# Attention's sums of exponentials leave GpSimd, one key tile of 16 goes to TensorE, and the quantization units are spread anew

**Profiler page.** The page is one execution under the profiler, slowest core; times in us unless marked ns, Lnnn a source line. Parts: engine busy times, 40 slices in busy tenths (PEclk is TensorE's granted clock), DMA queues, the critical chain, the costliest instruction groups (busy, mean ns, idle before and its releaser), DMA issues.

```text
span 3866.4 us, 33054 instructions; the slowest of 8 cores (3844.4 to 3866.4 us)
## 1 busy us (share of the span) xinstructions
PE 3296.8 (85%) x9464; PEld 1329.6 (34%) x9464; DVE 2507.5 (65%) x2298; ACT 1061.6 (27%) x1168; POOL 946.8 (24%) x446
## 2 busy tenths in 40 slices
PE   3628787887898999999996888998698899998699
PEld 1213333333232323333232333443243344443244
DVE  4617887343899999999986998579400117379500
ACT  1325555301454555555551001110000011110000
POOL 5112212111344555554441221002211000001211
PEclk7769999999899999999998999999899899999899
DMA  5342323332322122122106544221243322221242
GB/s 156 94 128 85 93 82 93 120 133 79 115 93 99 69 101 101 58 81 100 39 9 215 185 153 130 71 77 51 84 125 130 109 76 77 78 77 49 69 139 89
DMA packets 221031, 377.85 MB, mean 98 GB/s; under 512 B 81332, under 2 KB 104884, under 8 KB 213176
## 3 DMA queue, kind: packets, MB, share of 16 engines
q1 hardware_dynamic: 220856, 375.74, 30.5%
HBM read 252.20 MB, written 123.48 MB: 97 GB/s over the span
## 4 chain that ended last, share of the span: by engine, by line
PE 49%; DVE 25%; issue 14%; DMA 5%; SPq 3%; ACT 2%; POOL 2%; DVEq 1%; ACTq 0%; POOLq 0%
PE psA L1569 13%; PE psA L1610 9%; PE psB L1274 7%; PE psA L1237 5%; PE psB L1569 3%; PE psB L1610 3%; PE psB L1237 2%; PE psA L621 2%; DVE esum L1327 2%; DVE hs L225 2%; DVE hs L240 1%; SPq L381 1%; DVE H L246 1%; DVE hs L234 1%; PE psA L595 1%
## 5 line engine op out<-in xcount | busy, mean ns | idle before, releaser
L1569 PE MATMUL psA<-xq,gring 128*128 128x512 f32 x1936 | 861.5, 602 | 104.5 <-DVE G L1713 60.1
L1569 PEld LDWEIGHTS psA<-xq,gring 128*128 128x128 f32 x1936 | 373.6, 194 | 582.0 <-issue 582.0
L1327 DVE TENSOR_TENSOR esum<-esum,E 128x1024 f32<-128x1024 f32 x288 | 473.3, 1643 | 35.3 <-ACT E L1304 28.9
L1274 PE MATMUL psB<-E,V 128*64 128x512 f32 x2048 | 484.0, 605 | 5.6 <-DMA V<-v_sp 5.6
L1304 ACT ACTIVATE E<-psA,small 128x1024 f32<-128x1024 f32 x341 | 363.2, 1111 | 388.8 <-PE psA L1237 367.3
L595 PE MATMUL psA<-x,wring 128*128 128x512 f32 x672 | 324.8, 640 | 131.9 <-ACT zX L811 95.9
L1237 PE MATMUL psA<-Q,K 64*128 64x512 f32 x1364 | 343.5, 619 | 1.0 <-DVE vo L1021 1.0
L1327 POOL TENSOR_TENSOR esum_p<-esum_p,E 128x1024 f32<-128x1024 f32 x96 | 268.7, 2799 | 284.3 <-ACT E L1304 282.3
L1610 PE MATMUL psA<-H,dring 128*128 128x512 f32 x440 | 201.3, 615 | 86.8 <-DVE H L266 66.1
L1274 PEld LDWEIGHTS psB<-E,V 128*64 128x64 f32 x2048 | 135.3, 138 | 335.8 <-issue 335.8
L595 PEld LDWEIGHTS psA<-x,wring 128*128 128x128 f32 x672 | 136.8, 207 | 320.2 <-issue 320.2
(11 more groups left out here) (226 smaller groups left out, 4214.8 us busy)
## 6 DMA issues: line engine op xcount, KB each, us to landing
gring<-wgu_d SPq DMA_DIRECT2D x308, 256.0 KB, 2.7
dring<-wd_d SPq DMA_DIRECT2D x56, 704.0 KB, 5.2
wqb_x<-wgu SPq DMA_DIRECT2D x18, 1024.0 KB, 4.9
wgu_d<-wqb_x SPq DMA_DIRECT2D x36, 512.0 KB, 3.6
wqd_x<-wd SPq DMA_DIRECT2D x10, 1024.0 KB, 4.8
wgu_d<-wqb_s SPq DMA_DIRECT2D x18, 512.0 KB, 4.4
x<-x_fm SPq DMA_DIRECT2D x8, 1024.0 KB, 16.9
zt<-zt SPq DMA_DIRECT2D x16, 512.0 KB, 4.1
```

The source lines that it names most:

```text
L1274: ins = e.matmul(bank(6 + i % 2)[par * 64:(par + 1) * 64, :], V[:, t * 128 + par * 64:t * 128 + (par + 1) * 64], E[:, par * 512:(par + 1) ...
L1327: e.tensor_tensor(bufs[i % 2], bufs[i % 2], E, A.add).then_inc(*s.inc(name, i, t))
L1569: ins = e.matmul(bank(3 * w + BANK_OF[P]), gring[b % 16][:, kt * 128:(kt + 1) * 128], xq_blk(xb)[:, kt * 512:(kt + 1) * 512], start=(kt == ...
```

**Old kernel.**

- median of 3 runs: 3892.11 us (3871.97 to 3912.47)
- the profiled execution, its own time: 3867.96 us
- its span on the slowest core: 3866.4 us
- busy: TensorE (PE), VectorE (DVE), ScalarE (ACT), GpSimd (POOL): 3296.8, 2507.5, 1061.6, 946.8 us
- PE waiting in the projections for ACT: L595 <- zX L811, L595 <- zY L811: 95.9 us, 31.7 us
- PE waiting for esum in attention: L1258 psB, L1258 psA <- DVE esum L1327: 45.1 us, 28.5 us
- PE waiting in gate and up: L1569 <- DVE G L1713, <- DMA gring, <- DMA xq: 60.1, 28.1, 16.3 us
- PE waiting at the start of down: L1610 <- DVE H L266, <- DVE H L1724: 66.1 us, 20.7 us

**Task.**

```python
x = L0_attn_x                                   # [8, 2048, 1024], f32
xn = layernorm(x)
Q = poincare_fully_connected(xn, z_q, b_q, 1.0) # x @ (z / |z|), then arcsinh, sinh and a norm
K = poincare_fully_connected(xn, z_k, b_k, 1.0)
V = xn @ w_v.T + b_v                            # 16 heads of 64
probs = softmax(einsum('bhqd,bhkd->bhqk', Qh, Kh) / 8)
att = einsum('bhqk,bhkd->bhqd', probs, Vh)
# blocks of 16 along the last dim: scale = max|x|/6, values rounded to the FP4 grid, times scale
q4 = fp4_quant_dequant
gate, y = q4(xn) @ q4(w_gate).T, q4(xn) @ q4(w_up).T       # I = 2816
out = x + att + q4(silu(gate) * y) @ q4(w_down).T
```

**Modification.**

- `sums`: the sum over the keys no longer has a GpSimd part. VectorE adds tiles 0 to 14 (14 adds for each iteration instead of 10); tile 15 goes to TensorE directly. Four products, each on 32 columns of the array, write four rows groups of one bank, and a further product with `pick` (0 and 1) spreads and adds them; ScalarE copies between the two.
- Block sums of weight units in attention (`wgu_sum`) and of the down weights (`wd_sum`) go from GpSimd to VectorE, as 4 more steps of a unit (`sums_steps`). Those of H (`h_sum`) go to VectorE as well.
- Units: 16 instead of 24 of xn in the projections; 5 instead of 4 of weights in V, now in two buffers; in attention 17 of weights and 4 of the down weights, none of xn; 8 of the down weights in gate and up of c = 0; 8 units of xn (128x1024, `xqc`) in down of c = 0.
- Down begins with four products that need no block sums of H (three before), and 12 loads of gate weights for c = 1 are issued during down of c = 0.

```diff
-POOL_TILES = (1, 4, 7, 10, 13)
-DVE_TILES = tuple(t for t in range(NTILE) if t not in POOL_TILES)
-NE = 14
-XU_A = 24
-WU_V = 4
-FILL = 8
+PE_TILES = (15,)
+DVE_TILES = tuple(t for t in range(NTILE) if t not in PE_TILES)
+NE = 16
+XU_A = 16
+WU_V = 5
+FILL = 5
...
-    XW = [("w", u) for u in range(WU_V, 22)]
-    B_UNITS = [("x", 0), ("x", 1)] + XW
+    ND_C = 8
+    B_UNITS = [("w", u) for u in range(WU_V, 22)] + D_UNITS[ND_C:]
+    B_STEPS = [22 if unit[:2] == ("d", 2) else 20 for unit in B_UNITS]
+    B_TILES = NITER * NTILE - 20
...
+    def sums_steps(e, key, a, b, c, d, s1, s2, s4):
+        e.wait_ge(*s.at("quant", key, "done"))
+        e.tensor_tensor(s1, c, d, A.add).then_inc(*s.inc("dsum", key, "S1"))
+        yield
+        e.wait_ge(*s.at("dsum", key, "S1"))
+        e.tensor_tensor(s2, s1, a, A.subtract).then_inc(*s.inc("dsum", key, "S2"))
+        yield
+        e.tensor_tensor(c, a, c, A.subtract).then_inc(*s.inc("dsum", key, "S3"))
+        yield
+        e.wait_ge(*s.at("dsum", key, "S2"))
+        e.tensor_tensor(s4, b, s2, A.subtract).then_inc(*s.inc("dsum", key, "S4"))
+        yield
...
-                elif n > NIT and ((n - NIT - 1) * 9 + k) % 7 < 3:
-                    pump(vsteps, 5)
+                elif n == NIT + 1:
+                    pump(vsteps, 2 if k < 8 else 0)
+                elif n > NIT + 1 and (n, k) != (NIT + 2, 0):
+                    pump(vsteps, 4)
...
         def sums(n, i):
             free_bank(n)
+            es = esum[i % 2]
+            last = Et[(i * NTILE + PE_TILES[0]) % NE]
+            e.wait_ge(*s.at("exp", i, PE_TILES[0]))
             e.wait_ge(*s.at("esum", i, DVE_TILES[-1]))
-            e.wait_ge(*s.at("esum_p", i, POOL_TILES[-1]))
-            for part, es in enumerate((esum[i % 2], psum_[i % 2])):
-                for par in range(2):
-                    ins = e.matmul(bank(2 * (n % 3))[par * 64:(par + 1) * 64, :], ones[:, 0:64],
-                                   es[:, par * 512:(par + 1) * 512], start=(part == 0), stop=(part == 1))
-            ins.then_inc(*s.inc("sums", i))
+            for j in range(4):
+                e.matmul(bank(2 * (n % 3))[32 * j:32 * j + 32, :], ones[:, 0:32],
+                         (last, es)[j // 2][:, (j % 2) * 512:(j % 2 + 1) * 512], start=True, stop=True
+                         ).then_inc(*(s.inc("sums", i) if j == 3 else s.inc("sums", i, j)))
+
+        def spread(n, i):
+            e.wait_ge(*s.at("rsum", i, "copy"))
+            e.matmul(bank(2 * (n % 3) + 1), pick, rr[i % 2], start=True, stop=True).then_inc(*s.inc("spread", i))
...
-                want = (i * NTILE + t + 1) * 2 // 3
+                want = (i * NTILE + t + 1) * sum(B_STEPS) // B_TILES
                 pump(steps, want - done)
...
-        k = 0
-        for i in range(NITER):
-            for t in range(NTILE):
-                if t in POOL_TILES:
-                    esum_add(e, "esum_p", psum_, POOL_TILES, i, t)
-                if ch == 1 and t == 5 and hp < 7:
-                    q_scale(e, hp + 1)
+        for hp in range(1, 8):
+            q_scale(e, hp)
...
+                if c == 0:
+                    for b in {24: range(5), 25: range(5, 10), 26: range(10, 12)}.get(n - 1, ()):
+                        load_gate(e, 1, b)
...
-            for idx in range(3):
+            for idx in range(4):
                 down(c, idx, range(10))
-            for idx in range(3):
+            for idx in range(4):
                 down(c, idx, range(10, 11))
...
-                fill(i, 5 if c == 0 and i < 6 else 4)
+                fill(i, 4)
...
-            h_sums(c, 3)
-            for st in range(3):
+            for st in range(4):
+                for T in (T3, T2):
+                    h_sum(e, c, st, T)
+            for st in range(4):
                 h_sum(e, c, st, T1)
+            for st in range(4):
+                h_sum(e, c, st, T4)
+            csteps = xqc_steps(e) if c == 0 else iter(())
...
+                if n in XQC_AT:
+                    pump(csteps, 8)
```

More of the change, by code:

```diff
@@ L272, in pump @@
                 return
-    XW = [("w", u) for u in range(WU_V, 22)]
-    B_UNITS = [("x", 0), ("x", 1)] + XW
-    B_LAST = {("w", u): k for k, (kind, u) in enumerate(B_UNITS) if kind == "w"}
     D_UNITS = [("d", 0, P) for P in range(4)] + [("d", 1, P) for P in range(4)] + \
               [("d", 2, 0), ("d", 3, 0), ("d", 2, 1), ("d", 3, 1)]
+    ND_C = 8
+    B_UNITS = [("w", u) for u in range(WU_V, 22)] + D_UNITS[ND_C:]
+    B_LAST = {unit: k for k, unit in enumerate(B_UNITS)}
+    B_STEPS = [22 if unit[:2] == ("d", 2) else 20 for unit in B_UNITS]
+    B_TILES = NITER * NTILE - 20
     def grid8(x):
@@ L299, in wqv_steps @@
                 e.wait_ge(*s.at(f"spill{1}{0}", 2 * NIT - 1))
-            yield from quant(e, ("w", u), grid8(wqv["x"]), wqv["m"], wqv["a"], [16], 2)
+            yield from quant(e, ("w", u), grid8(wqv[b]["x"]), wqv_m, wqv_a, [16], 2)
+    def sums_steps(e, key, a, b, c, d, s1, s2, s4):
[10 more added lines that the diff above has]
+        yield
@@ new lines, in unit_steps @@
+    def unit_steps(e, unit, bufs, M, small_):
+        x, sm = bufs["x"], bufs["s"]
+        if unit[0] == "w":
+            n, X, masks, parts, x4, s3 = 1, grid8(x), [16], 2, x, sm
+        else:
+            pairs, w, _ = unit_shape(unit)
+            n = len(pairs)
+            X, masks, parts = {0: (grid8(x), [16], 2), 1: (grid8(x), [16], 2),
+                               2: (x.rearrange("p (g j w) -> p g j w", g=4, j=4), [1, 2], 2),
+                               3: (x[:, 0:1024].rearrange("p (g j w) -> p g j w", g=4, j=2), [1, 2, 4], 1)}[unit[1]]
+            x4, s3 = x[:, 0:n * 4 * w], sm[:, 0:n * 3 * w]
+        x4, s3 = x4.rearrange("p (i b n) -> p i b n", i=n, b=4), s3.rearrange("p (i b n) -> p i b n", i=n, b=3)
+        yield from quant(e, unit, X, M, small_, masks, parts)
+        yield from sums_steps(e, unit, *(x4[:, :, i, :] for i in range(4)), *(s3[:, :, i, :] for i in (1, 0, 2)))
@@ L302, in wqb_steps @@
     def wqb_steps(e):
         for k, unit in enumerate(B_UNITS):
-            x = wqb[k % 3]["x"]
             e.wait_ge(*s.at(f"wqb_in{k % 3}", k))
[L306 to L309, removed]
+            yield from unit_steps(e, unit, wqb[k % 3], wqb_m, wqb_a)
     def wqd_steps(e):
-        for k, unit in enumerate(D_UNITS):
-            _, st, P = unit
-            x = wqd[k % 2]["x"]
+        for k, unit in enumerate(D_UNITS[:ND_C]):
@@ L315, in wqd_steps @@
             e.wait_ge(*s.at(f"wqd_in{k % 2}", k))
[L316 to L322, removed]
+            yield from unit_steps(e, unit, wqd[k % 2], hm, hs)
@@ L324, in program, with xqc_steps @@
+    def xqc_steps(e):
+        for u in range(8):
+            e.wait_ge(*s.at("xqc_in", u))
+            yield from quant(e, ("xqc", u), xqc.rearrange("p (g j w) -> p g j w", g=2, j=8), xqc_m, xqc_s, [16], 2)
     H3 = H.rearrange("p (t w) -> p t w", w=1024)
@@ L543, in stage1_sync @@
                     load_wqv(e, 0)
[L544 to L548, removed]
+                if (vi, slot) in WQV_AT:
+                    u = WQV_AT.index((vi, slot))
+                    store_wgu(e, u, wqv[wqv_buf(u)], f"wq_out{wqv_buf(u)}", "v", u)
+                    if u + 2 < WU_V:
+                        load_wqv(e, u + 2)
                 spill_v(e, 2 * NIT + 2 * vi + w, q)
             if vi == 1:
+                load_wqv(e, 1)
                 load_pair(e, 0)
@@ L1176, in load_wqb @@
             e.wait_ge(*s.at(f"wqb_out{k % 3}", k - 3))
[L1177 to L1180, removed]
+        if unit[0] == "w":
+            e.dma_start(out=x, in_=dram["wgu"][unit[1]]).then_inc(*s.dma(f"wqb_in{k % 3}", k))
         else:
-            e.dma_start(out=x, in_=dram["wgu"][unit[1]]).then_inc(*s.dma(f"wqb_in{k % 3}", k))
+            load_wd(e, unit, x, f"wqb_in{k % 3}", k)
     def store_wqb(e, k):
         unit = B_UNITS[k]
[L1186 to L1194, removed]
+        if unit[0] == "w":
+            store_wgu(e, unit[1], wqb[k % 3], f"wqb_out{k % 3}", k)
         else:
-            store_wgu(e, unit[1], bufs, f"wqb_out{k % 3}", k)
+            store_wd(e, unit, wqb[k % 3], f"wqb_out{k % 3}", k)
     def attn_sync(e):
@@ L1201, in attn_sync @@
             load_wqb(e, k)
-        k = 3
+        k, last = 3, len(B_UNITS) - 3
+        e.wait_ge(*s.at("wq_out0", "v", 4))
+        e.wait_ge(*s.at("wq_out1", "v", 3))
         for b in range(6):
@@ L1212, in attn_sync @@
                     store_att(e, i - 1)
-                while k < len(B_UNITS) and unit_at(k - 3) + 5 <= i * NTILE + t:
+                while k < len(B_UNITS) and unit_at(k - 3) + 3 <= i * NTILE + t:
                     load_wqb(e, k)
                     k += 1
-        for j in range(len(B_UNITS) - 3, len(B_UNITS)):
+                while last < len(B_UNITS) and unit_at(last) + 3 <= i * NTILE + t:
+                    store_wqb(e, last)
+                    last += 1
+        for j in range(last, len(B_UNITS)):
```

(106 more changed lines are left out.)

146 lines of the change are left out of this document (71 added, 75 removed).

**Estimate beforehand.** Attention was taken to be bound by VectorE. Gains of 20 (attention), 35 (gate and up), 30 (down), 10 (start of c = 1), 15 (projections) and none in V sum to 110 us, 100 kept: 3,792 us, between 3,715 and 3,885.

**Effect.** Change in run time: -7.3%.

The changed kernel is faster: the ratio to the kernel before is 0.9275, with a 95% interval of 0.9179 to 0.9371. Its two quickest runs took 3604.92 and 3605.68 us, those of before 3871.97 to 3912.47 us. The two others (3738.98 and 3859.98 us), and some of the experiments' runs, were lengthened by a lower TensorE clock on one die and are left out of what follows, where a profile of such a run is read on the cores of the other die.

What follows compares the result with a forecast made beforehand.

Steps and rivals of the forecast that it cites:

- the side: Whole kernel: faster by over 1% at chance 0.77, within 1% at 0.14, slower by over 1% at 0.09.
- the term: Attention: VectorE's instructions shorten without GpSimd's adds, an iteration goes from 34.2 to 33.4 us, a gain of some 20 us.
- the old limit: Attention: bound by VectorE, busy for 417.93 of 430 us, against 400.88 for TensorE.
- 35 forecast: Gate and up of c = 0: four units fewer take about 60 us off VectorE, worth 35 us.
- 15 forecast: Projections: 8 units fewer, about 70 us of VectorE, meet 66 us of TensorE idle in 400, worth 15 us.
- Mostly behind ScalarE: Projections: where TensorE's 66 us of idle time in 400 were said to lie, so only 15 us gained.
- forecast nothing: V: with a fifth unit, no gain.
- forecast 40: Down: faster quantization, a fourth product and first products without sums, 30 us; start of c = 1: earlier gate loads, 10 us.
- The way to the slower side: Attention: adds stay at 1.5 us or above, stretching it by 90 us; with stalls in V and down, 3,920 us.

**Why the prediction was wrong: the side was right, the gain less than half of what was measured.**

**The main cause.** TensorE waited for VectorE, and VectorE was relieved wherever that was so: in attention GpSimd's adds no longer stand in its way, and in gate and up and in the projections it has fewer units. In the changed kernel, five unused GpSimd adds an iteration lengthen attention from 1,038 to 1,248 us and the kernel from 3,605 to about 3,801 us; with three of four GpSimd adds left out of the kernel before, its attention falls from between 1,108 and 1,122 us to between 1,037 and 1,043. So attention could take over GpSimd's adds and block sums, hold 21 units instead of 20, and still become 84 us shorter. That room let four down units leave gate and up, where VectorE was full. The eight units of xn that left the projections went elsewhere, into down of c = 0, where VectorE had been busy for 83 of 333 us. Put back alone, four down units lengthen gate and up by 88 us, and eight units of xn the projections by 49 us.

**Attention: the mechanism was right, the term mis-sized (20 us forecast, 83.6 measured).** The forecast took VectorE's adds at 1.22 us and its one-operand steps at 0.69 us once GpSimd is quiet; the adds took 1.228 us on average, and the two kinds of one-operand steps 0.684 and 0.799. It then added up durations to 32.4 us of VectorE for an iteration, divided by 97%, and let VectorE set a pace of 33.4 us. Measured were 986.9 / 32 = 30.8 us of VectorE and 32 us for the iteration. The step that failed is that sum, and the pace taken from it. A duration in the trace is longer than an instruction's share of the engine: adds of 1.22 us begin 1.13 to 1.14 us after one another,

```profile
1200.02 1.22 DVE L1395 TENSOR_TENSOR esum<-esum,E 128x1024 f32<-128x1024 f32 x1
1201.15 1.22 DVE L262 TENSOR_TENSOR wqb_x<-wqb_x,wqb_m 128x1024 f32<-128x1024 f32 x1
1202.29 1.22 DVE L1395 TENSOR_TENSOR esum<-esum,E 128x1024 f32<-128x1024 f32 x1
1203.42 1.22 DVE L265 TENSOR_TENSOR wqb_x<-wqb_x,wqb_m 128x1024 f32<-128x1024 f32 x1
```

(VectorE's instructions in the changed kernel: start us, duration us.) Count times mean over all of VectorE's lines in attention gives 1,052 us, or 32.9 an iteration, while the engine was busy for 986.9: 2.0 us an iteration, 0.07 for each of its 29 instructions, are counted twice in a sum of durations. By the Trainium skill, "Perfetto Trace Analysis", section "Optimizing Scalar/DVE Operations", a profiled latency is longer than the time for which the engine is busy, as the write acknowledgement overlaps with the next instruction; the trace agrees in the overlap, 0.08 us between successive adds, and does not show what it consists of.

And VectorE no longer set the pace. It was busy for 99% and 95% of two stretches of 480 and 500 us that make up most of attention, but TensorE, at 99% busy and a clock of 0.99 to 1.00, waited only 20 us for it in all; and with three of four GpSimd adds left out of the kernel before VectorE was busy for only 84% and attention took the same 1,039 us. Dividing by 97% carried the old limit over into a stage with a new one. The forecast that TensorE's sums cost what they did was off by little: with the spreading product they keep it busy for 105 us instead of 84, and TensorE in all of attention for 1017.7 instead of 1025.2. The rate is worth 32 x 2.2 = 70 us. Most of the rest is at the seam to gate and up: TensorE had waited 16.3 us there for the load of xq, which was issued at 2055.5 us, after the last stores of attention's units and 4 us after the last product of attention; in the changed kernel the last unit is done earlier, the load is issued at 1895.5 us, while attention still runs, and the wait is gone.

**Gate and up of c = 0: right mechanism, half the size (35 forecast, 72.2 measured).** The forecast took 60 us off VectorE net of block sums, which is near (509.8 to 439.8 us of busy time), and let little more than half of it come through. This is the stage in the kernel before (length, busy us and count of PE, PEld, DVE, ACT, POOL, clock, DMA share, GB/s):

```profile
2067.00:2682.00 615.00, 546.32 (x1232) 239.19 (x1232) 509.82 (x496) 66.28 (x111) 66.98 (x50) 0.94 0.39 125
```

All of it came through: TensorE's idle time fell from 68.7 to 10.7 us, and its clock rose from 0.94 to 0.99, with the same instructions busy for 14 us less. With four down units put back into the stage, 85 us of VectorE cost 88 us. GpSimd does no work there in that kernel, so it is the units and not GpSimd.

**Projections: same fault (15 forecast, 48.8 measured).** TensorE's waits there are for ScalarE, and the forecast took VectorE's units to be mostly beside the point. But ScalarE in turn waits for VectorE's own share of the work (cX), between whose instructions the units' steps run: two such waits fell from 91.0 and 56.8 us to 66.3 and 23.9. With eight units fewer TensorE's waits for ScalarE fell by 52 us, and with the eight units put back alone both returned in full (97.2 and 57.2 us, and 129.9 for TensorE). "Mostly behind ScalarE" named the last link of the wait for its cause.

**V: forecast nothing, measured 26.7 us.** VectorE waited 64.0 us for loads of weights into its one buffer, and TensorE 34.1 us for VectorE's evictions behind them. With two buffers and other places for the steps these are 10.0 and 5.8 us, for one unit more:

```profile
DVE wqv_a L225 <- DMA wqv_x<-wgu: 64.0, 4, 19.4
...
DVE wqv_a L227 <- DMA wqv_x<-wgu: 10.0, 3, 8.8
...
PE psA L621 <- DVE vo L1021: 34.1, 2, 17.8
...
PE psA L661 <- DVE vo L1061: 5.8, 1, 5.8
```

(L225 and L621 before, L227 and L661 after.) The forecast counted the fifth unit and left out the second buffer. Which of the two parts did it, buffer or places, was not run alone, so this cause is argued from the waits.

**Down and the start of c = 1: forecast 40, measured 31, near by luck.** The waits for H at the two starts of down fell from 86.8 to 26 us, by twice the 30 that were forecast, and the wait for gate weights (28.1 us) went, where 10 was forecast. Most of these 89 us did not come through, by waits and times that the forecast did not have: 17.4 us for ScalarE's copy of O in down of c = 0 and 8.7 in down of c = 1 (1.0 each before), 18.4 us for xq at the start of c = 1, and 7 us more for TensorE's same products in the two stages; another 7 us of the shorter waits for H fall into gate and up of c = 0 in a count by stage. The wait for xq comes from the units of xn that moved into down: with four of them there instead of eight it is 5.6 us, and down of c = 0 is 12.6 us shorter. The one for O stays at 17.8 us then; ScalarE itself waited there for stores of the output, 64.9 us in down of c = 0 where it had been 33.5, and why these took longer is open. Of all parts of down none was changed back alone but the units of xn.

**The way to the slower side** was that adds stay at 1.5 us or above and attention is stretched by 90 us. It did not come, but it was the right danger: with five unused GpSimd adds an iteration in the changed kernel, VectorE's adds took 1.56 us and attention 1,248 us, 127 more than before.

**What to carry to other kernels.**

An engine that helps another and takes its turns from it is no help: before giving GpSimd elementwise work beside a full VectorE, compare the duration of VectorE's own instructions in a stretch where GpSimd works and in one where it doesn't. In a stage where the full engine ends last, work taken off it counted in full here, and again a little through TensorE's clock; a wait put down to a further engine can still be paid to the full one. To find an engine's load from rows, take busy time or the distance between starts, not the sum of durations (32.9 us against 30.8 here), and ask anew which engine sets the pace after the change.

**What the runs showed of the hardware that had not been expected.**

- VectorE and GpSimd adds of f32 in SBUF take turns by whole instructions, in the two pairs that were looked at. There a GpSimd add of 128x1024 needs 1.75 us once it has its turn; its recorded 2.4 and 3.6 us hold the wait for VectorE. Five such adds put beside an iteration cost VectorE 1.38 us each; three left out of the kernel before gave it 1.7 us each and took its add from 1660 to 1351 ns.
- A one-operand step of VectorE is held up too: the int32 step of 128x1024 takes 1546 ns on average beside all GpSimd work of the kernel before, 858 beside the five unused adds, and 684 in the changed kernel.
- A VectorE reduction of 128x2048 takes 3.70 us beside the five unused GpSimd adds and 3.72 us without them.
- VectorE's instructions overlap by about 0.08 us when nothing holds them: 1.22 us long, 1.13 to 1.14 us from start to start.
- The granted clock of TensorE, the mean over its two levels, was lower where it was idle for longer: 0.93 in gate and up with 84 us idle of 630, 0.99 with 11 us idle of 543, and 0.932 against 0.951 over the whole spans of before and after.
